# Graph layer, count stage: one side group a round over ten full blocks, fourteen side groups behind the dense rounds

**Profile.** How to read it: one execution, slowest core, us unless ns; L and a number is a source line. 1 busy time by engine, 2 the same in 40 slices (tenths; PEclk the granted TensorE clock), 3 DMA queues, 4 the chain that set the end, 5 groups by cost and what they waited for, 6 DMA issues and landing times. The chain is left out here.

```text
span 6764.0 us, 150858 instructions
## 1 busy us (share of the span) xinstructions
PE 5254.0 (78%) x39159; PEld 4319.2 (64%) x39160; DVE 3551.7 (53%) x11397; ACT 1668.6 (25%) x3086; POOL 4523.7 (67%) x4187
## 2 busy tenths in 40 slices
PE   4875777777777777788888878888888888877887
PEld 4863566666666666566666666666666666666666
DVE  8996766666666655544344444434444444444344
ACT  3224444444444431211111111111111111111110
POOL 1017766666666673677777777777777777777776
PEclk9988888888888888888888888888888888888888
DMA  8315777777777776433333333333333333333333
GB/s 141 43 20 127 185 197 195 197 196 199 190 197 195 197 196 173 129 83 84 84 84 84 84 84 84 84 83 84 84 84 84 84 84 84 84 84 84 83 84 69
DMA packets 703432, 793.30 MB, mean 117 GB/s; under 512 B 475359, under 2 KB 529345, under 8 KB 702815
## 3 DMA queue, kind: packets, MB, share of 16 engines
q1 hardware_dynamic: 486608, 563.05, 28.9%
q0 software_dynamic: 216704, 228.83, 18.3%
HBM read 554.41 MB, written 237.00 MB: 117 GB/s over the span
## 5 line engine op out<-in xcount | busy, mean ns | idle before, releaser
L1608 POOL DMA_INDIRECT p_got<-p_tab,idx_d x3136 | 2967.0, 946 | 972.8 <-issue 876.5
L840 POOL DMA_INDIRECT sum_tab<-val_s,idx_s x784 | 1246.9, 1590 | 608.2 <-ACT val_s L954 384.0
L1598 DVE TENSOR_TENSOR h<-z,nb 128x512 f32<-128x512 f32 x784 | 542.4, 692 | 1597.5 <-PE z L1574 1585.2
L1594 ACT ACTIVATE h<-z,b_col 128x512 f32<-128x512 f32 x784 | 539.0, 688 | 3402.4 <-PE z L1734 3343.4
L1009 PE MATMUL out_ps<-gw,a_got 121*128 121x144 bf16 x10152 | 1003.3, 241 | 374.0 <-DVE big L1081 332.0
L1568 PEld LDWEIGHTS z<-ident_f,p_got 128*128 128x128 f32 x3136 | 424.5, 163 | 1346.3 <-DMA p_got<-p_tab,idx_d 1179.7
L1568 PE MATMUL z<-ident_f,p_got 128*128 128x128 f32 x3136 | 603.7, 325 | 746.6 <-DMA p_got<-p_tab,idx_d 746.3
L1009 PEld LDWEIGHTS out_ps<-gw,a_got 121*128 121x128 fp8e4 x10152 | 809.4, 105 | 474.0 <-issue 398.3
L988 PE MATMUL a_ps<-tile_r,pair_l 128*128 128x288 fp8e5 x4704 | 976.5, 310 | 172.0 <-DVE tile_r L1067 115.6
L1574 PEld LDWEIGHTS z<-w_sb,h 128*128 128x128 f32 x6272 | 1052.8, 238 | 59.0
L1574 PE MATMUL z<-w_sb,h 128*128 128x128 f32 x6272 | 1041.3, 321 | 0.0
(11 more groups left out here) (199 smaller groups left out, 3895.9 us busy)
## 6 DMA issues: line engine op xcount, KB each, us to landing
a_got<-a_tab SPq DMA_DIRECT2D x297, 576.0 KB
a_tab<-stage SPq DMA_DIRECT2D x294, 576.0 KB
rel<-rel_row SPq DMA_DIRECT2D x392, 192.0 KB
p_got<-p_tab,idx_d POOLq DMA_INDIRECT x3136
src_bc<-src_row SPq DMA_DIRECT2D x196, 128.0 KB
ef<-in_edge_t SPq DMA_DIRECT2D x392, 64.0 KB
q_win<-q_tab SPq DMA_DIRECT2D x784, 24.0 KB
sum_tab<-val_s,idx_s POOLq DMA_INDIRECT x784
```

The costliest lines, as they stand in the source:

```text
L840: pool.indirect_dma_start(sum_tab[j], bass.IndirectOffsetOnAxis(idx_s[s][:, j:j + 1], 0), val_s[s][:, j, :], None, compute_op=ALU.add).the ...
L1608: pool.indirect_dma_start(p_rows[:, j, :], None, p_tab, bass.IndirectOffsetOnAxis(idx[:, j:j + 1], 0)).then_inc(landed, 16)
```

**Old kernel.**

- time, median of 3 runs: 6750.49 us (6749.47 to 6755.61)
- the profiled execution: time, span: 6765.82 us, 6764.0 us
- PE busy over the span: 5254.0 us (78%)
- PE weight loads: 4319.2 us (64%)
- DVE busy: 3551.7 us (53%)
- ACT busy: 1668.6 us (25%)
- POOL busy: 4523.7 us (67%)
- mean granted TensorE clock: 0.873
- scatters to sum_tab, 784: 1246.9 us, 1590 ns each

**Task.**

```python
edge_index = jnp.stack([src, dst])
h = jnp.maximum(_layernorm(x, axis=-1), 0.0)
# _L0_gnn_ref(h, edge_index, W, b):
row, col = edge_index
deg = jnp.bincount(row, length=n)
deg_inv_sqrt = jnp.where(deg > 0, rsqrt(deg), 0.0)
norm = deg_inv_sqrt[row] * deg_inv_sqrt[col]
msg = norm[:, None] * x[col]
agg = jax.ops.segment_sum(msg, row, num_segments=n)
out = relu(agg @ W.T + b)
# then x + out, and a second layer with a three-step MLP per edge, summed by target
```

**Patch.** The number of dense rounds becomes a multiple of eleven: 110 rounds in ten full blocks, and 124 side groups are left. One side group goes with each dense round, thirteen with the rounds that have units alone, and one comes after them. The paired buffers of a side group become single ones (`val_s` stays double). `idx_s` has a column of its own for every tile of every side group, so that writing it waits for no scatter. The three steps of VectorE on a side group stand at windows 2, 4 and 5 of the round, where they all stood at windows 2 and 8. The keys of a round are copied, half a round at a time, from the long arrays at a register's offset to two small tiles, and the one-hots read them at fixed places. There are two homes of saved matrices for three, and the padding of the last block falls away.

```diff
-SIDE = 2
...
-    ROUNDS = NG // (ROUND * WIN_TILES // GROUP + SIDE)
+    ROUND_TILES = ROUND * WIN_TILES
+    ROUNDS = NG * GROUP // (ROUND_TILES + GROUP) // FOLD * FOLD
...
-    NS = -(-DW // (ROUND * FOLD))
-    NWP = NS * ROUND * FOLD
-    HOMES = 3
+    NS = ROUNDS // FOLD
+    HOMES = divisor(NS, 3)
...
+            word_now = sb("word_now", [P, ROUND_TILES], F32, life)
+            code_now = sb("code_now", [P, ROUND_TILES], F32, life)
...
-            idx_s = [sb(f"idx_s{k}", [P, GROUP], I32, life) for k in range(SIDE)]
+            idx_s = sb("idx_s", [P, SG * GROUP], I32, life)
...
-                PICK_AT = (2, 8)
-                MIX_AT = (8, 20)
-                SUM_AT = (11, 23)
-                MIX_KEPT_AT = (3, 9)
-                VAL_KEPT_AT = (5, 11)
+                PICK_AT = 2
+                MOVE_AT = 4
+                NUMBER_AT = 5
+                MIX_AT = 8
+                SUM_AT = 13
+                MIX_KEPT_AT = 3
+                VAL_KEPT_AT = 6
...
-                    for r in range(max(ROUNDS, due(NS - 1, ROUND - 1) + 1)):
+                    for r in range(SG):
...
-                        if r < ROUNDS:
-                            for k in range(SIDE):
-                                scatter(r * SIDE + k)
+                        scatter(r)
...
-                    body(0, ROUND)
-                    with act.Fori(1, ROUNDS) as r:
-                        body(r, ROUND)
+                    for r in range(2):
+                        body(r, r)
+                    with act.Fori(1, ROUNDS // 2) as t:
+                        for s in range(2):
+                            body(act.snap(t * 2 + s), s)
+                    for e in range(ROUNDS, SG):
+                        keep_mix(e)
+                        keep_val(e, e % 2)
...
                     sweep(pe, DW, LAG, body)
+                    for e in range(ROUNDS + LAG, SG):
+                        mix_rows(e)
+                        sum_rows(e)
...
                     def one_hots_r(r, i):
                         wait_past(dve, built, r * ROUND + (i - 3))
                         dve.sem_inc(turn, 1)
+                        if i % HALF_ROUND == 0:
+                            dve.wait_ge(keys_copied, r * 2 + (i // HALF_ROUND + 1))
+                            dve.sem_inc(turn, 1)
                         for j in range(WIN_TILES):
-                            t = (r * ROUND + i) * WIN_TILES + j
+                            t = i * WIN_TILES + j
                             dve.tensor_scalar(tile_r[i % 4 * WIN_TILES + j][:, :], iota_r[:, :],
-                                              key_r[:, bass.ds(t, 1)], key_w[:, bass.ds(t, 1)], ALU.is_equal,
+                                              word_now[:, t:t + 1], code_now[:, t:t + 1], ALU.is_equal,
                                               ALU.mult).then_inc(r_ready, 1)
+
+                    def copy_keys(r, part):
+                        width = ROUND_TILES // 2
+                        at = bass.ds(r * ROUND_TILES + part * width, width)
+                        wait_past(dve, r_ready, r * ROUND_TILES + (part - 1) * width)
+                        dve.sem_inc(turn, 1)
+                        to = slice(part * width, (part + 1) * width)
+                        dve.tensor_copy(word_now[:, to], key_r[:, at])
+                        dve.tensor_copy(code_now[:, to], key_w[:, at]).then_inc(keys_copied, 1)
...
                         dve.wait_ge(away_ready, e + 2)
                         dve.sem_inc(turn, 1)
-                        scatters_landed(dve, e - 1)
-                        dve.tensor_tensor(idx_s[k][:, :], away_s[k][:, :], src_s[:, at], ALU.add).then_inc(idx_ready, 1)
-
-                    def body(r, u, seg, n, sb_index, home, tail=0, more=True):
+                        dve.tensor_tensor(idx_s[:, at], away_s[:, :], src_s[:, at], ALU.add).then_inc(idx_ready, 1)
+
+                    def body(r, u, seg, n, sb_index, home, tail=0):
                         for i in range(ROUND):
                             if i < n:
                                 if i % 2 == 0:
                                     one_hots_l(r, i)
                                 one_hots_r(r, i)
-                                for s in range(SIDE):
-                                    if i == PICK_AT[s]:
-                                        pick_same(r * SIDE + s, r, s)
+                                if i == HALF_ROUND // 2:
+                                    copy_keys(r, 1)
+                                if i == HALF_ROUND + HALF_ROUND // 2:
+                                    copy_keys(r + 1 if isinstance(r, int) else dve.snap(r + 1), 0)
+                            if i == PICK_AT:
+                                pick_same(r)
+                            if i == MOVE_AT:
+                                move_same(r)
+                            if i == NUMBER_AT:
+                                number(r)
                             if i == 3 and u is not None:
                                 add_out(u, seg, sb_index > 0, tail)
```

More of the change, by code:

```diff
@@ L102, in like @@
     def like(r):
-        return (built(r), r // FOLD, built(r + 1) > 0) if built(r) else (0, -1, False)
+        return (built(r), r // FOLD) if built(r) else (0, -1)
     body(0, None, None, built(0), 0, 0)
@@ L118, in sweep @@
                 hi += 1
-            n, home, more = like(u + lo + lag)
+            n, home = like(u + lo + lag)
             if hi - lo == 1:
-                body(u + lo + lag, u + lo, lo, n, sb, home, 0, more)
+                body(u + lo + lag, u + lo, lo, n, sb, home)
             elif n == 0 and lo == 1 and sb == units // FOLD - 1:
@@ L125, in sweep @@
                         k = eng.snap(t * 2 + (2 - other))
-                        body(eng.snap(k + (u + lag)), eng.snap(k + u), k, n, sb, home, 1 + other, more)
+                        body(eng.snap(k + (u + lag)), eng.snap(k + u), k, n, sb, home, 1 + other)
             else:
                 with eng.Fori(lo, hi) as k:
-                    body(eng.snap(k + (u + lag)), eng.snap(k + u), k, n, sb, home, 0, more)
+                    body(eng.snap(k + (u + lag)), eng.snap(k + u), k, n, sb, home)
             lo = hi
@@ L173, in build_gnn @@
     assert FOLD * SEG >= NP and ROWS <= P and NW % 2 == 0 and DW >= LAG * ROUND and BLKS == 9
-    assert SG == SIDE * ROUNDS and DG % HG == 0 and NS % HOMES == 0 and NWP <= NW
+    assert ROUNDS + LAG < SG <= ROUNDS + LAG + 1
     assert NG % UNROLL == 0 and NG % DEPTH == 0 and NG >= 3 * DEPTH and H == P
@@ L180, in build_gnn @@
     sum_tab = [dram(f"sum_tab{k}", [NPP, F], F32) for k in range(TABLES)]
-    a_tab = [dram(f"a_tab{k}", [NWP // HOMES // READ // FOLD, P, FOLD, READ, HALF], U16) for k in range(NS // (NS // HOMES))]
+    a_tab = [dram(f"a_tab{k}", [DW // HOMES // READ // FOLD, P, FOLD, READ, HALF], U16) for k in range(HOMES)]
     src_row = dram("src_row", [SG, W], U16)
@@ L400, in build_gnn @@
             GROUPS = ROUND // READ
-            PIECES = NWP // HOMES // READ // FOLD
-            BLANK = [len([q for q in range(FOLD) if ((NS - 1) * FOLD + q) * ROUND + g * READ >= DW]) for g in range(GROUPS)]
-            ZEROS = 1 + 2 * TABLES + sum(BLANK) + HOMES * FOLD
+            PIECES = DW // HOMES // READ // FOLD
+            ZEROS = 1 + 2 * TABLES + HOMES * FOLD
             assert NB % 2 == 0 and CHUNKS % 2 == 0 and NB <= CHUNKS <= P
-            assert 0 < min(BLANK) and READ * HALF <= 2 * NF and DW % READ == 0
+            assert READ * HALF <= 2 * NF and DW % READ == 0
             block = ctx.enter_context(nc.Block())
@@ L419, in _ @@
                 sp.wait_ge(ext_saved, 32)
-                low_tab = ext_tab[0:1, 0:NWP].rearrange("o (s q i) -> o q s i", q=FOLD, i=ROUND)
+                low_tab = ext_tab[0:1, 0:DW].rearrange("o (s q i) -> o q s i", q=FOLD, i=ROUND)
                 for q in range(FOLD):
@@ L440, in _ @@
                                           [PIECES, P - ROWS, READ * HALF])).then_inc(tables_set, 16)
[L441 to L446, removed]
                 sp.wait_ge(ids_copied, 2)
@@ L751, in build_gnn @@
             count_f = sb("count_f", [1, NG], F32, life)
-            move_s = sb("move_s", [P, SG * GROUP], F32, life)
[L753 to L760, removed]
-            idx_s = [sb(f"idx_s{k}", [P, GROUP], I32, life) for k in range(SIDE)]
+            word_now = sb("word_now", [P, ROUND_TILES], F32, life)
+            code_now = sb("code_now", [P, ROUND_TILES], F32, life)
+            src_bc = sb("src_bc", [P, W], U16, life)
+            pick = sb("pick", [P, GROUP, P], BF16, life)
+            same_s = sb("same_s", [P, GROUP], F32, life)
+            hot_s = sb("hot_s", [P, QR, GROUP], BF16, life)
+            mix = sb("mix", [QR, W], BF16, life)
+            g_win_s = sb("g_win_s", [QR, F], BF16, life)
+            val_s = [sb(f"val_s{k}", [P, GROUP, F], F32, life) for k in range(2)]
+            idx_s = sb("idx_s", [P, SG * GROUP], I32, life)
```

(118 more changed lines are left out.)

8 lines of the change are left out of this document (4 added, 4 removed).

**Outcome.** Run time went down by 5.4%.

The kernel with the change takes 6383.14 us (median of 8 runs, 6378.23 to 6387.73), the kernel before 6750.24 us (8 runs, 6747.33 to 6755.61): a ratio of 0.9455, 95% interval 0.9445 to 0.9465, or 367 us less. The profiled executions took 6383.98 and 6765.82 us; that of before lay 16 us over its median, so the two differ by 382 us, and sums taken from their traces come out 15 us too large.

A forecast was written before the change was run, and what follows sets the result against it. It took TensorE's flow, freed of nearly all its stall, to set the dense rounds: -276 us with units, -70 us without, +50 us behind them, sum -296 us, so 6450 us, range 6370 to 6540.

The forecast's parts named there:

- The reading of the stall: Dense rounds: DVE waits 3.25 us for scatters, its add follows, TensorE stands 4.07 us; nearly all of that would go.
- the size of a round: Dense rounds with units: 15.3 us each for 20.7 us; 97 such rounds for 85, -276 us.
- The allowance of 1.1 us: Dense rounds with units: 14.2 us of undisturbed flow raised to 15.3 us for leftover waits, clock and DMA.
- The rounds without units: Thirteen dense rounds bound by the two groups' chain: from 17.4 us to 12 us each, -70 us.
- the tail: Behind the dense rounds: 10 us for unit rounds carrying a group, 20 us last group and drain, 20 us scans; +50 us.
- The clock: Dense rounds with units: named with leftover waits and DMA as reason to take 15.3 us, not 14.2 us.
- The place of the steps: Dense rounds: move and number go behind DVE's add, helping nearly the whole 4.07 us TensorE stall to go.
- The key copies: VectorE in dense rounds: copying the keys adds back about 0.4 us a round.
- The other side: Dense rounds: DMA engines set the pace at 195 GB/s, 18.9 us a round, about 6800 us; slower was given 0.03.

**Why the prediction was right.**

It forecast a faster kernel, 6450 us in a range of 6370 to 6540 us; 6383 us is measured, near the low end.

**The main cause of the measured outcome is that VectorE no longer waits for a scatter to land in the middle of its program.** Given alone to the kernel before, with its two side groups a round, the own columns for the indices took the time to 6414 us, a ratio of 0.9477 where the whole change has 0.9455: 96% of the gain by the ratios. Before, VectorE stood 3.25 us in a round (3.6 us on average) for the scatters of the round before; its add of out_ps and its next one-hot tiles came behind that, and TensorE stood 4.07 us for the add (4.5 us on average). The waits view of the kernel before, 1000 to 2200 us (total us, times, longest us), shows both:

```profile
PE out_ps L1009 <- DVE big L1081: 258.4, 58, 5.9
...
DVE idx_s L1106 <- DMA sum_tab<-val_s,idx_s: 208.6, 58, 5.0
```

and that of the kernel after, same stretch, has nothing left for idx_s but a neighbour on VectorE:

```profile
PE out_ps L1002 <- DVE big L1090: 14.9, 22, 4.1
...
DVE idx_s L1118 <- DVE away_s L1111: 2.8, 13, 0.2
```

The Trainium skill says in "PSUM — Partial Sum Buffer", under "Engine vs sequencer instructions", that VectorE's queue is strictly first in, first out. The trace agrees. The last products for the add end at 1605.36 us, idx_s is written at 1609.80 us and the add starts at 1610.69 us (timeline of the kernel before):

```profile
1605.01 0.35 PE L1009 MATMUL out_ps<-gw,a_got 121*128 121x144 bf16 x3
...
1610.69 1.63 DVE L1081 TENSOR_TENSOR big<-big,out_ps 128x432 f32 x3
```

**The reading of the stall was right; the size of a round was not.** The prediction saw the wait, the add behind it and the stall, and said that nearly the whole stall would go. It put the new round at 15.3 us, which it got from 14.2 us of undisturbed flow and 1.1 us for leftover waits, clock and DMA. Measured are 14.5 us: TensorE waits 0.39 us for the add, the clock is at its full level, and the DMA engines carry 264 GB/s (195 before) at a busy share of 0.89 without holding anyone for long. The allowance of 1.1 us was the mis-sized term; 0.3 us was due. Over 97 rounds with units the 0.8 us too much are 77 us. The rounds without units gave 20 us more than forecast and the tail cost 8 us more: together 89 us, less the 15 us by which the traces overstate, which is close to the 71 us that the sum (6454 us before rounding) was over. So the range held because one allowance was too wide and not because large errors met.

**The clock gave part of the gain.** The prediction named it only among leftover costs and gave it no gain of its own. With the own columns alone, TensorE's busy time for the same work in a round fell from 15.8 to 14.7 us as its granted clock rose from 0.87 to 0.97. So of the 3.9 us by which a round became shorter (20.7 to 16.8 us), 1.1 us is faster work and the rest is idle time gone.

**The place of the steps.** The prediction also counted on the two steps of VectorE that end in writing idx_s going behind the add. With them back ahead of the add, at window 2, and no wait, the kernel takes 6535 us, 152 us more than with the change. With the steps behind the add and the wait put back there it takes 6620 us, 237 us more; with steps and wait ahead of the add it takes 7333 us, 950 us more, slower than before the change. The ratios to the kernel before, which leave the chip out, are 0.9653, 0.9781 and 1.0842, where the change has 0.9455. The last shows too that one side group a round does not of itself shorten the wait: the scatters of a group begin in the second half of a round and end in the next one.

**Rounds without units.** The prediction had them fall from 17.4 to 12 us, 70 us in all (93 ScalarE instructions in 100 us, from which it took the first figure, are 17.2 us at 16 to a round; that is worth 3 us). In the timeline of TensorE in the kernel after, the groups' first products lie 10.3 us apart:

```profile
543.02 0.54 PE L1015 MATMUL mix_ps<-pick,hot_s 128*96 128x128 bf16 x4
...
553.30 0.54 PE L1015 MATMUL mix_ps<-pick,hot_s 128*96 128x128 bf16 x4
```

so the thirteen rounds gave about 90 us. Why they came to 10.3 us and not 12 was not tried.

**The tail.** +50 us were forecast: 10 us for unit rounds that carry a group, 20 us for the last group and its drain, 20 us for the uncovered scans. From the last one-hots of the dense rounds to the next stage it was 116.3 us before (2496.2 to 2612.5 us) and is 174.0 us now (2052.9 to 2226.9 us), +58 us; without the fourteen groups the kernel takes 6320 us, 63 us less. The sum was right, its parts were not. A unit round with a group took 9.5 us for 7.7 us (means of thirteen, from add to add), where GpSimd's scatters (7.4 us) would have allowed the old pace. VectorE waited for the group's source row in all fourteen groups, up to 9.1 us and 79.2 us in all, and TensorE in turn waited up to 1.2 us for the comparison made with that row (8.7 us in all). The row has a single buffer now, but that hardly held its load: SyncE waited once, for 0.9 us, until VectorE had done with the buffer. The load stands in SyncE's program behind those of the matrices, and there SyncE waited 59 us for unit products (2056 to 2190 us). The loss is some 24 us in thirteen rounds, for 10 us forecast, the scans are 24 us bare, and about 10 us are left for the last group and its drain, for 20 us; how the loss of a round parts between that load, the group's own products and the scatters was not tried.

**The key copies** were put down as 0.4 us a round on VectorE. They take 0.33 us, and without them the kernel takes 6382 us, the same: VectorE does not set the round.

**The other side.** That the DMA engines would hold the round at 195 GB/s, for 6800 us, did not come: they moved 264 GB/s, so 195 GB/s was what the stalled rounds asked for and not what the DMA engines could do.

**The balance.** Dense rounds, first to last one-hots: 1991.4 us before, 1633.2 us with the own columns alone, 1544.7 us with the whole change. The change of one group a round over 110 rounds for 98, with the new places, thus gave 88 us more. The tail took 54 us of that back (174.0 us for 120.2 us with the own columns alone) and the stages ahead of and behind the two 5 us, which leaves the 30 us by which the whole change is ahead in the traces. With the own columns and two groups a round GpSimd had no time to spare (busy for 333.53 of 400 us, the rest gaps between its issues); with one group it is busy for 211.15 us. That fits a round that GpSimd held at 16.8 us and that one group lets fall to 14.5 us, but how the 88 us part between the count, the places and the rounds without units was not tried.

**What to carry to other kernels.**

A wait that protects a few bytes of a buffer can cost a large share of a stage when it stands in the program of an engine that feeds the busiest one: look for the add or copy that comes behind it, and give the small buffer a column for every use. Where such a wait must stay, put it behind whatever the busiest engine wants next; here the same wait cost 237 us behind the add, and ahead of the add 798 us over the same steps without it. When work is moved behind a loop to balance it, ask what the end of the loop used to cover.

**What the hardware showed that was not expected.**

- The cost of a stall on TensorE is more than its length. The six unit matmuls right after a wait of 4.07 us took 0.88 us, and 0.56 us after one of 0.39 us; over 400 us of the stage the granted clock was 0.87 with the stall, 1.00 without it, and 0.79 with one of 7.10 us. A short stall need not do this: with the wait put back behind the add TensorE stood 1.68 us for one-hot tiles in a round, and the clock was 1.00 all the same.
- The 16 DMA engines moved 264 GB/s at a busy share of 0.89 in this mix of 576 KB matrix transfers, row gathers and accumulating scatters, for 195 GB/s at 0.75 before. Their queues took that rise without a new wait of size: TensorE waited 3.6 us for a_got in 1200 us, all of it behind the dense rounds. The busy share is no measure of the rate: with the own columns alone and two side groups a round it was 0.91 at 242 GB/s.
- VectorE reading its two key columns at a register's offset, or at a fixed place in a small tile, made no difference: 358 ns for a one-hot tile in both.
